# Projecting the queries of all eight head pairs in the second attention of a stacked block

## The chip, the cores and the metric

One Trainium2 chip, all 8 of its cores. Each core computes one of the 8 batch elements by itself (128 positions of 256 values, all weights shared), with no traffic between cores. The time is device microseconds of the slowest core for one launch. The float32 work of TensorE is done as two matmul records for each product, so the timeline counts twice as many records as the code has `mm` calls for float32 operands.

## The reference, cut to what matters

```python
x = x + tanh(g_xattn[0]) * L0_xattn(layernorm(x), ctx, ctx)       # 32 query heads
x = x + tanh(g_ffn[0])   * L0_ffn(layernorm(x))                   # int8-quantised SiLU FFN
x = x + tanh(g_xattn[1]) * L1_xattn(layernorm(x), ctx)            # the stage that is changed
x = x + tanh(g_ffn[1])   * L1_ffn(layernorm(x))                   # 4-bit weights, with LoRA

def L1_xattn(hidden_q, kv_c):       # 16 heads; K=128, D_CQ=192, R=64, D_C=64, 128 positions
    q_hk  = (hidden_q @ Wq.T).reshape(B, S, 16, 128)
    q_big = einsum('bshk,hkq->bshq', q_hk, w_kc_q)       # 192 wide
    q_big = rope(q_big);  kv_r = rope(kv_c)
    q_r = einsum('bshq,hqr->bhsr', q_big, W_qr)          # projected to 64
    k_r = einsum('bld,hdr->bhlr', kv_r, W_kr)
    attn = softmax(einsum('bhsr,bhlr->bhsl', q_r, k_r))
    ctx_c = einsum('bhsl,bld->bhsd', attn, kv_r)
    return einsum('bhsd,hkd->bhsk', ctx_c, w_kc_kv).reshape(B, S, 2048) @ Wo.T
```

The inputs come from `setup_inputs()` of the reference, which fixes seeds and scales; nothing in the kernel's timing depends on the values.

## The kernel before, in words

The kernel is one hand-ordered program per engine; every engine runs its list strictly in order, and semaphores tie the lists together. SP issues all loads at the start, one after the other (lines 305 to 361). The first attention and the first feed-forward run until some 34 us. The change lies in what follows, the second attention.

**Preparation.** `keys1` makes the 16 heads' rotated keys `krT`. `fold_out(h)` (PE, L979) multiplies `w_kc_kv` of a head with its slice of `Wo`, so that the attention's output needs one product per head pair; four heads share one PSUM bank and ACT's `fold_out(r)` (L511) takes a bank to `N2`, two pairs at a time. Heads 0 to 7 are folded in the gaps of the first feed-forward. Heads 8 to 15 are folded at L1339, inside the query stage. `fold_T(r)` (PE L1148, ACT L518) multiplies `W_qr` with the keys for four head pairs, `TGROUPS` = (2, 3) and (6, 7), and leaves "folded keys" `T` of 192 rows per head. `fold_T(0)` stands behind the last product of the first feed-forward, `fold_T(1)` behind the first `queries1`.

**Queries, by head pair n = 0 to 7.** `queries1(n)` on PE (`wq_s`), copied by ACT to `qT`; `big(n)` on PE (`kcq_s`) into bank 6 or 7; `rope(n)` on DVE (L836: one 512-wide multiplication, two 256-wide ones) into a ring of four buffers `qr` and a ring of three `tt`; POOL adds the two (L473), for n = 7 DVE does (`rope_sum`). Then there are two ways to the scores. For pairs 0, 1, 4, 5 (`Q_PAIRS`), `projected1` on PE (`wqrT_s`, 192 to 64), copied by ACT to `qpT`, and `scores1` with two products against `krT`. For pairs 2, 3, 6, 7 (`T_PAIRS`), `scores1` with four products of `qr` against `T`, and no projection.

**Softmax, by group g of heads** (`SGROUPS`: 4, 4, 4, 2, 2 heads). DVE `maximum1(g)` (L864 or L867, then the small L869), ACT `exp1(g)` (L628, one activation per head), DVE reciprocal `over_sums1(g)`, the multiplication with it on POOL for groups 0 and 1 (L485) and on DVE for 2 to 4 (`normalise1`), PE transposes `probs1(g)`, ACT copy, PE `values1(g)`, a copy to `cxT` (`contexts1`: ACT, for group 1 DVE at L926), PE `outputs1(g)` into bank 6.

**Beside it** the 4-bit weights of the second feed-forward are brought to float32: `up_scales(b)` and `down_scales(b)` (PE) spread the scales over a bank and DVE's `dequant_up(b)` (L889) and `dequant_down(b)` (L897) multiply. `up_scales(0)` needs `lu_ready` (three steps on DVE and POOL, L820, L465, L900) and `expand_ready`, ACT's cast at L642, which waits for the loads of `ex_in` and `rope_s` (`l_tables`).

The order of PE is written out at L1331 to L1390, DVE's at L899 to L932, ACT's at L641 to L672, POOL's at L467 to L488. POOL, after the addition for n = 2, waits for all small loads (L476) and copies two small tiles (L477, L479). PSUM is full: each of the 8 banks serves several stages, so a product often waits until another engine has read the bank.

Of the kernel before, what the change touches and what calls it, by code (L numbers as in the profile page):

```python
# [6 lines left out]
ALU = mybir.AluOpType  # L7
# [82 lines left out]
def stacked_ffn_attention_kernel(nc, x, ctx_kv, consts, shift_masks, expand, g_xattn, g_ffn, w1, w2, wkr, wqr, wqr_t, wo_t, kckv, wq_t, kcq, rope_q,  # L90
                                 up_a, up_b, dn_a, dn_b, b_up, b_dn, upq_t, dnq_t, scales, out):
    with ExitStack() as stack:  # L92
# [116 lines left out]
        l_w1, l_w2, l_kr, l_wqr, l_out = many("l_w1_", 2), sem("l_w2"), sem("l_kr"), sem("l_wqr"), many("l_out", 3)  # L209
        l_wq, l_kcq, l_wqrT, l_small = many("l_wq", NG), many("l_kcq", NG), sem("l_wqrT"), sem("l_small")  # L210
# [27 lines left out]
        krT_full, krT_ready, T_full, T_ready = sem("krT_full"), sem("krT_ready"), sem("T_full"), sem("T_ready")  # L238
# [4 lines left out]
        nm1_ready, exp1_done, rs1_ready, norm1_ready = sem("nm1_ready"), sem("exp1_done"), sem("rs1_ready"), sem("norm1_ready")  # L243
        qp_full, qp_ready = sem("qp_full"), sem("qp_ready")
# [25 lines left out]
        xT3_bank, xT4_bank = ([bank[i][:, 0:P] for i in pair] for pair in ((2, 1), (5, 2)))  # L270
# [10 lines left out]
        def score_of(k):  # L281

            g = [k in range(*r) for r in SGROUPS].index(True)
            at = k - SGROUPS[g][0]
            if k // 2 in T_PAIRS:
                return score_bank[g][:, at * P:(at + 1) * P]
            return (odd_bank if k % 2 else score_bank[g])[:, at // 2 * P:(at // 2 + 1) * P]
# [4 lines left out]
        ups_bank = [bank[i] for i in (6, 7, 5, 4)]  # L292
        dns_bank = bank[7]
# [7 lines left out]
        def _(sp):  # L301
# [38 lines left out]
            load(wqr_s[:], wqr, l_wqr)  # L340
# [27 lines left out]
        def _(pool):  # L368
# [93 lines left out]
            gp.tensor_scalar(w2c[:, 1], w2c[:, 0], 1.0 / QMAX, QEPS, ALU.mult, ALU.max).then_inc(w2_inverse, 1)  # L462
            power(2)
            pool.wait_ge(lu_rest_ready, 1)
            gp.tensor_copy(lu_part[:], lu_b[:]).then_inc(lu_part_ready, 1)  # L465
# [25 lines left out]
        def _(act):  # L491
# [25 lines left out]

            def fold_T(r):  # L518

                act.wait_ge(T_full, r + 1)  # L520
                dst = T[0:HALF, 4 * r:4 * r + 4, :].rearrange("p (a e) c -> p e a c", e=2)
                sc.copy(dst, PB[1 - r][0:HALF, :].rearrange("p (e a c) -> p e a c", e=2, a=2)).then_inc(T_ready, 1)  # L522
# [89 lines left out]
            fold_out(0)  # L612
            fold_out(1)
            fold_T(0)
# [5 lines left out]
            def projected1(i):  # L620
                act.wait_ge(qp_full, i + 1)
                sc.copy(qpT[:, i, :], qp_bank[:, i * P:(i + 1) * P]).then_inc(qp_ready, 1)
# [20 lines left out]
            queries1(0)  # L643
            fold_T(1)
            queries1(1)
            queries1(2)
            fold_out(2)
            fold_out(3)
            queries1(3)
            queries1(4)  # L650
            projected1(0)
            projected1(1)
            sc.activation(junk[:, 0:1], junk[:, 1:2], ACT.Exp)
            queries1(5)
            exp1(0)
            queries1(6)
            queries1(7)
            projected1(2)
            exp1(1)
            projected1(3)  # L660
            probs1(0)
            contexts1(0)
# [20 lines left out]
        def _(dve):  # L683
# [150 lines left out]

            rstd2 = inverse_root(2)
            def rope(n):  # L836
# [6 lines left out]
                if n >= QR_RING:  # L843
                    dve.wait_ge(s1_full, n - QR_RING + 1)
# [14 lines left out]
            def maximum1(g):  # L859
                k0, k1 = SGROUPS[g]  # L860
                n = k1 - k0
                dve.wait_ge(s1_full, k1 // 2)
                if k0 // 2 in T_PAIRS:
                    v.tensor_reduce(mx1[:, k0:k1], score_bank[g][:, 0:n * P].rearrange("p (h s) -> p h s", s=P), X, ALU.max).then_inc(max1_done, 2)  # L864
                else:
                    for e, b in enumerate((score_bank[g], odd_bank)):
                        v.tensor_reduce(mx1[:, k0 + e:k1:2], b[:, 0:n // 2 * P].rearrange("p (h s) -> p h s", s=P), X, ALU.max).then_inc(max1_done, 1)  # L867
                dve.wait_ge(max1_done, 2 * (g + 1))
                v.tensor_scalar(nm1[:, k0:k1], mx1[:, k0:k1], rstd2, -1.0, ALU.mult, ALU.mult).then_inc(nm1_ready, 1)  # L869
# [29 lines left out]
            dve.wait_ge(lu_part_ready, 2)  # L899
            v.scalar_tensor_tensor(lu_slots[:], lu_part[:], minus_w3, lu_b[:], ALU.mult, ALU.add).then_inc(lu_ready, 1)  # L900
            dequant_up(0)
            dequant_up(1)
            rope(0)
            rope(1)
            dequant_up(2)
# [6 lines left out]
            over_sums1(0)  # L912
            maximum1(1)
            rope(6)
            over_sums1(1)
            rope(7)
            maximum1(2)
            rope_sum(7)
            maximum1(3)
            maximum1(4)  # L920
            dequant_down(0)
            normalise1(2)

            k0, k1 = SGROUPS[1]
            dve.wait_ge(pv1_full, 2)
            v.tensor_copy(cxT[:, k0 // 2:k1 // 2, :], score_bank[1][:, 0:(k1 - k0) // 2 * P].rearrange("p (a s) -> p a s", s=P)).then_inc(cxT_ready[1], 1)  # L926
            dequant_down(1)
            normalise1(3)
# [33 lines left out]
        def _(pe):  # L962
# [185 lines left out]
            def fold_T(r):  # L1148

                if r == 0:  # L1150
                    pe.wait_ge(l_wqr, 16)
                for a, p in enumerate(TGROUPS[r]):
                    for hf in range(2):
                        for e in range(2):
                            rows = slice(64 * e, 64 * e + 64)
                            ins = mm(bank[6 - 2 * r + e][0:HALF, (2 * a + hf) * P:(2 * a + hf + 1) * P], wqr_s[rows, 2 * r + a, hf * HALF:(hf + 1) * HALF], krT[rows, p, :])
                ins.then_inc(T_full, 1)

# [59 lines left out]
            fold_T(0)  # L1218
# [5 lines left out]
            def queries1(n):  # L1224
                if n % 2 == 0:
                    pe.wait_ge(l_wq[n // 2], 16)
                if n >= 4:
                    pe.wait_ge(ql_ready, n - 1)
# [8 lines left out]
            def big(n):  # L1237
# [26 lines left out]
            def scores1(n):  # L1264
                g = [2 * n in range(*r) for r in SGROUPS].index(True)
                if n in (4, 6):
                    pe.wait_ge(ql_ready, n + 3 if n == 4 else NR)
                if n == 4:
                    pe.wait_ge(exp1_done, 1)
                if g == NSG - 1:  # L1270
                    pe.wait_ge(qp_ready, len(Q_PAIRS))
                if n in T_PAIRS:
                    pe.wait_ge(T_ready, T_PAIRS.index(n) // 2 + 1)
                    pe.wait_ge(qr_ready[n], 1)
                    for e in range(2):
                        for hf in range(2):
                            ins = mm(score_of(2 * n + e), qr[n % QR_RING][0:HALF, e, hf * P:(hf + 1) * P],
                                     T[0:HALF, 2 * T_PAIRS.index(n) + e, hf * P:(hf + 1) * P], hf == 0, hf == 1)
                else:
                    i = Q_PAIRS.index(n)  # L1280
                    pe.wait_ge(qp_ready, i + 1)
                    for e in range(2):
                        rows = slice(64 * e, 64 * e + 64)
                        ins = mm(score_of(2 * n + e), qpT[rows, i, :], krT[rows, n, :])
# [250 lines left out]
```

## Time and profile before

| | us |
|---|---|
| median of 3 runs | 94.77 |
| lowest and highest | 92.13, 95.13 |
| the profiled execution's own time | 92.67 |
| its span on the slowest core (core 1) | 90.9 |
| span of cores 0 to 7 | 89.6, 90.9, 90.9, 89.6, 90.7, 89.6, 89.6, 89.6 |
| busy on core 1: PE, DVE, ACT, POOL | 80.7, 60.9, 45.3, 32.5 |
| granted TensorE clock, every core | 1.000 |

The span runs from a core's first to its last instruction; the execution's time has 1.77 us around it. PE is TensorE's matmuls, PEld its weight loads, DVE is VectorE, ACT ScalarE, POOL GpSimd, SP the engine that issues the loads. A timeline merges successive records of one kind; the bracket at the end of a line tells how long the engine had stood idle before it and what ended that. Matmuls are pipelined, so a line's busy time reaches some 0.1 to 0.15 us into the next one; differences of start times tell what a step costs PE.

### The profile page before, as it was taken

Reading aid. Unit: us, or ns where it says so; the run is one execution under the profiler, and the core shown is the slowest. Engines: PE = TensorE matmul, PEld = TensorE weight load, DVE = VectorE, ACT = ScalarE, POOL = GpSimd, SP = SyncE. Lnnn points to the kernel's source line nnn. Section 1 sums busy time; section 2 is a strip of 40 time slices with the busy share of each in tenths; the row PEclk is TensorE's granted clock in tenths of the full one; section 3 lists DMA queues with packets and bytes.
Section 4 is the critical chain, followed back from the end, with each engine's and each line's share of the span. In section 5 each row is a group of like instructions: output and inputs, shape, how many; then the busy total and the mean of one; then the engine's idle time right before and its main releaser. Section 6 shows DMA issues by size and latency. Waiting matters only on the chain.

```text
span 90.9 us, 1857 instructions; the slowest of 8 cores (89.6 to 90.9 us)
## 1 busy us (share of the span) xinstructions
PE 80.7 (89%) x673; PEld 59.4 (65%) x673; DVE 60.9 (67%) x158; ACT 45.3 (50%) x130; POOL 32.5 (36%) x70
## 2 busy tenths in 40 slices
PE   4987889989959996895999899999899989899990
PEld 4854554418736754692688688988594656688880
DVE  1389999897999979681358856796778942770011
ACT  5015444899995969028621162488299350206100
POOL 6195510688758100540025492554930000200000
PEclk9999999999999999999999999999999999999999
DMA  1499886999999999999986200000000000000011
GB/s 41 82 201 226 303 243 135 357 291 257 279 318 341 335 312 294 248 238 336 346 229 202 115 11 0 0 0 7 0 0 0 0 0 0 7 0 0 0 30 31
DMA packets 5397, 13.21 MB, mean 145 GB/s; under 512 B 1390, under 2 KB 2478, under 8 KB 5004
## 3 DMA queue, kind: packets, MB, share of 16 engines
q1 hardware_dynamic: 5388, 13.10, 50.3%
q8 instruction: 5, 0.08, 0.4%
q14 instruction: 4, 0.03, 0.1%
HBM read 12.97 MB, written 0.13 MB: 144 GB/s over the span
## 4 chain that ended last, share of the span: by engine, by line
PE 29%; SPq 22%; DMA 20%; issue 15%; DVE 5%; POOL 3%; ACT 2%; POOLq 1%
SPq L303 22%; DMA rope_s<-in_rope_q 20%; PE PB L964 19%; PE PA L964 10%; DVE arena L848 2%; DVE arena L850 1%; POOL arena L473 1%; DVE arena L889 1%; POOL arena L485 1%; ACT T L522 1%; POOL tb L487 1%; POOLq L92 1%; ACT ex L642 1%; ACT arena L618 0%; DVE yo L959 0%
## 5 line engine op out<-in xcount | busy, mean ns | idle before, releaser
L473 POOL TENSOR_TENSOR arena<-arena 96x512 f32<-96x512 f32 x7 | 8.9, 1266 | 8.4 <-DVE arena L850 8.3
L374 POOL TENSOR_TENSOR rv<-rv,neghalf 128x1 f32<-128x1 f32 x4 | 2.3, 566 | 21.9 <-DVE rv L698 21.9
L848 DVE TENSOR_TENSOR arena<-PB,rope_s 96x512 f32<-96x512 f32 x8 | 5.5, 686 | 6.7 <-PE PB L964 6.7
L964 PE MATMUL PA<-xT,wq_s 128*128 128x128 f32 x64 | 8.7, 281 | 0.4 <-DVE xT L831 0.4
L964 PE MATMUL PB<-arena,kcq_s 128*96 128x128 f32 x64 | 8.7, 279 | 0.0
L964 PEld LDWEIGHTS PA<-xT,wq_s 128*128 128x128 f32 x64 | 7.7, 191 | 1.1 <-issue 0.9
L964 PEld LDWEIGHTS PB<-arena,kcq_s 128*96 128x96 f32 x64 | 7.3, 163 | 1.1 <-issue 1.0
L964 PE MATMUL PB<-at 128*128 128x256 f32 x12 | 5.3, 629 | 1.2 <-DVE at L722 1.2
L628 ACT ACTIVATE arena<-PA,nm,rv 128x128 f32<-128x128 f32 x10 | 4.5, 460 | 3.4 <-DVE nm L869 3.3
L850 DVE TENSOR_TENSOR arena<-PB,rope_s 96x256 f32<-96x256 f32 x16 | 5.9, 410 | 0.0
L967 PE MATMUL PA<-cst,arena 128*128 128x128 f32 x38 | 5.5, 281 | 0.0
L964 PE MATMUL PB<-x 128*128 128x256 f32 (+1 forms) x18 | 5.5, 386 | 0.0
L964 PE MATMUL PA<-arena 48*128 48x128 bf16 (+2 forms) x72 | 4.4, 236 | 0.9 <-ACT arena L506 0.5
L964 PEld LDWEIGHTS PB<-at 128*128 128x128 f32 x12 | 3.9, 333 | 2.1 <-DVE at L722 1.2
L967 PEld LDWEIGHTS PA<-cst,arena 128*128 128x128 f32 x38 | 4.1, 141 | 1.6 <-ACT arena L533 0.8
L959 DVE SCALAR_TENSOR_TENSOR yo<-PB,rv,xb 128x128 f32<-128x128 f32 x2 | 0.7, 351 | 6.4 <-PE PB L964 6.4
L526 ACT ACTIVATE arena<-PA 128x1024 f32<-128x1024 f32 x4 | 4.0, 1022 | 2.0 <-PE PA L964 2.0
L964 PEld LDWEIGHTS PA<-arena 48*128 48x128 bf16 (+1 forms) x72 | 2.3, 93 | 3.8 <-issue 2.0
L618 ACT COPY arena<-PA 128x256 f32<-128x256 f32 x8 | 2.9, 374 | 3.7 <-PE PA L964 3.7
L746 DVE TENSOR_REDUCE mx<-PA 128x8 f32<-128x1024 f32 x4 | 4.7, 1216 | 0.0
L425 POOL TENSOR_SCALAR arena<-arena,w1c 128x256 f32<-128x256 f32 x9 | 4.4, 497 | 0.3
L964 PE MATMUL PB<-arena 128*128 128x128 f32 x32 | 4.3, 281 | 0.0
(247 smaller groups left out, 197.0 us busy)
## 6 DMA issues: line engine op xcount, KB each, us to landing
wq_s<-in_wq_t SPq DMA_DIRECT2D x4, 512.0 KB, 17.0
kcq_s<-in_kcq SPq DMA_DIRECT2D x4, 384.0 KB, 19.2
wo_s<-in_wo_t SPq DMA_DIRECT2D x2, 512.0 KB, 12.4
wo_s<-in_wo_t SPq DMA_DIRECT2D x1, 1024.0 KB, 11.4
arena<-in_upq_t SPq DMA_DIRECT2D x1, 1024.0 KB, 17.8
arena<-in_dnq_t SPq DMA_DIRECT2D x1, 1024.0 KB, 15.6
arena<-in_w SPq DMA_DIRECT2D x1, 768.0 KB, 7.9
w_rows<-in_w SPq DMA_DIRECT2D x1, 704.0 KB, 11.3
```

Of the source, the lines that this page charges most:

```text
L303: sp.dma_start(dst, src).then_inc(s, 16)
L374: gp.tensor_tensor(rv[n][:, 1:2], rv[n][:, 0:1], neghalf[:], ALU.pow).then_inc(ln_pow, 1)
L425: gp.tensor_scalar(w1_in[:, k, :], w1_in[:, k, :], w1c[:, 2, k:k + 1], MAGIC, ALU.mult, ALU.add).then_inc(w1q_ready, 1)
L473: gp.tensor_tensor(qr[n % QR_RING][0:HALF], qr[n % QR_RING][0:HALF], tt[n % TT_RING][0:HALF], ALU.add).then_inc(qr_ready[n], 1)
L526: sc.activation(PT[:, 2 * kp:2 * kp + 2, :].rearrange("p k c -> p (k c)"), PA[kp % 2][:], ACT.Exp, scale=SC0).then_inc(exp0_done, 1)
L618: sc.copy(qT[:, 2 * n:2 * n + 2, :], rope_stack(query_bank[n][:, 0:2 * P])).then_inc(ql_ready, 1)
L628: ins = sc.activation(P1[:, k, :], score_of(k), ACT.Exp, bias=nm1[:, k:k + 1], scale=rv[2][:, 4:5], accum_out=rs1[:, k:k + 1])
L746: v.tensor_reduce(mx0v[:, kp // PAIRS, :, kp % PAIRS, :], PA[kp % 2][:].rearrange("p (e g s) -> p e g s", e=2, s=P), X, ALU.max).then_inc( ...
L848: v.tensor_tensor(dst, q, cos.unsqueeze(1).broadcast_to([HALF, 2, 2 * P]), ALU.mult)
L850: ins = v.tensor_tensor(other[:, :, a * P:(a + 1) * P], q[:, :, (1 - a) * P:(2 - a) * P], rope_s[0:HALF, 1, a].unsqueeze(1).broadcast_to([ ...
L964: return nc.tensor.matmul(out_, lhsT, rhs, start=start, stop=stop, skip_group_check=True)
L967: return nc.tensor.transpose(out_, in_, ident)
```

## The change

All eight pairs take the way of the projection. `fold_T`, the tile `T`, the load `wqr` and their semaphores go. The load `wqr_t` now holds all 16 heads and comes in two halves of 384 KB: the first behind `wq` group 2, the second behind `wq` group 3. `qpT` has eight slots; the bank for projections is reused modulo 4. Projections 0 to 5 are copied by ACT, 6 and 7 by DVE. `fold_out` of heads 8 to 15 moves to where `fold_T(0)` stood, ahead of the transposes of `xh3`, with banks 6 and 7 instead of 5 and 4; ACT takes its four banks in one row. The odd heads' scores get a bank per group (5, 3, 5, 7, 0) instead of bank 5 for all, and the last `queries1` use bank 2 alone. `contexts1` of groups 0 and 1 are both done by DVE. On POOL the cast to `lu_part` comes ahead of `power(2)` and waits for `xh3_ready`; on DVE the product that ends `lu_slots` comes ahead of `inverse_root(2)`. The cast at L642 comes behind ACT's first `queries1` copy. The orders of PE, ACT and DVE are rewritten:

```diff
-TGROUPS = ((2, 3), (6, 7))
-T_PAIRS = [n for g in TGROUPS for n in g]
-Q_PAIRS = [n for n in range(NR) if n not in T_PAIRS]
+QP_ACT = 6
...
-        query_bank = [bank[i] for i in (0, 1, 2, 3, 2, 3, 2, 3)]
+        query_bank = [bank[i] for i in (0, 1, 2, 3, 2, 2, 2, 2)]
-        qp_bank, odd_bank = bank[4], bank[5]
+        qp_bank, odd_bank = bank[4], [bank[i] for i in (5, 3, 5, 7, 0)]
-        fold_bank = [bank[i] for i in (5, 4, 5, 4)]
+        fold_bank = [bank[i] for i in (5, 4, 6, 7)]
-        ups_bank = [bank[i] for i in (6, 7, 5, 4)]
-        dns_bank = bank[7]
+        ups_bank = [bank[i] for i in (5, 4, 5, 4)]
+        dns_bank = bank[5]
...
-            load(wqr_s[:], wqr, l_wqr)
             load_wq(0)
...
             load_kcq(1)
-            load(wqrT_s[:], wqr_t, l_wqrT)
             load_wq(2)
+            load(wqrT_s[:, 0:H1 // 2], wqr_t[:, 0:H1 // 2], l_wqrT[0])
             load_kcq(2)
             load_wq(3)
+            load(wqrT_s[:, H1 // 2:H1], wqr_t[:, H1 // 2:H1], l_wqrT[1])
             load_kcq(3)
... POOL
-            power(2)
             pool.wait_ge(lu_rest_ready, 1)
+            pool.wait_ge(xh3_ready, 1)
             gp.tensor_copy(lu_part[:], lu_b[:]).then_inc(lu_part_ready, 1)
+            power(2)
... ACT
-            fold_out(0)
-            fold_out(1)
-            fold_T(0)
+            for r in range(4):
+                fold_out(r)
+            queries1(0)
             act.wait_ge(l_tables, 32)
             sc.copy(ex[EXB:P]..., ex_in[EXB:P]).then_inc(expand_ready, 1)
             [queries1, projected1, exp1, probs1, now:]
+            queries1(1) queries1(2) queries1(3) queries1(4) projected1(0) queries1(5)
+            projected1(1) queries1(6) projected1(2) (table of Exp) queries1(7) projected1(3)
+            exp1(0) projected1(4) projected1(5) exp1(1) probs1(0) exp1(2) probs1(1) exp1(3) exp1(4) ...
... DVE
-                    dve.wait_ge(s1_full, n - QR_RING + 1)
+                    dve.wait_ge(qp_full, n - QR_RING + 1)
             [order, now:]
+            dequant_up(0) dequant_up(1) rope(0) dequant_up(2) rope(1) dequant_up(3) rope(2) rope(3)
+            rope(4) maximum1(0) rope(5) over_sums1(0) rope(6) maximum1(1) rope(7) rope_sum(7)
+            projected1(6) maximum1(2) projected1(7) over_sums1(1) maximum1(3) contexts1(0)
+            maximum1(4) normalise1(2) contexts1(1) dequant_down(0) normalise1(3) dequant_down(1)
+            normalise1(4) dequant_down(2) dequant_down(3)
... PE
             pe.wait_ge(krT_ready, 2)
-            fold_T(0)
+            for h in range(8, H1):
+                fold_out(h)
             pe.wait_ge(xh3_ready, 1)
...
+                if n == 7:
+                    pe.wait_ge(cxT_ready[0], 1)          # in scores1
             [order, now:]
+            queries1(0) queries1(1) queries1(2) up_scales(0) up_scales(1) big(0) queries1(3)
+            up_scales(2) big(1) up_scales(3) queries1(4) big(2) projected1(0) queries1(5) big(3)
+            projected1(1) scores1(0) queries1(6) big(4) projected1(2) scores1(1) queries1(7) big(5)
+            projected1(3) scores1(2) big(6) projected1(4) scores1(3) big(7) projected1(5) probs1(0)
+            scores1(4) projected1(6) scores1(5) projected1(7) scores1(6) values1(0) scores1(7)
+            probs1(1) outputs1(0) values1(1) down_scales(0) probs1(2) outputs1(1) down_scales(1)
+            probs1(3) probs1(4) values1(2) values1(3) values1(4) down_scales(2) outputs1(2)
+            down_scales(3) outputs1(3) outputs1(4) keep_warm(1, bank[3])
```

## Rows read from the trace of the kernel before

**Rows 1.** The page's first line: span of the slowest core, and the range.

```profile
span 90.9 us, 1857 instructions; the slowest of 8 cores (89.6 to 90.9 us)
```

**Rows 2.** PE's timeline, core 1: start us, busy us, engine, line, operation, count.

```profile
34.24 1.15 PE L964 MATMUL PB<-krT,wqr_s 64*96 64x128 f32 x16
36.17 0.44 PE L967 MATMUL PA<-cst,xh 128*128 128x128 f32 x2 [0.78 <-DVE xh L827]
37.05 1.13 PE L964 MATMUL PA<-xT,wq_s 128*128 128x128 f32 x8 [0.43 <-DVE xT L831]
...
42.25 0.60 PE L964 MATMUL PB<-lu_slots,ex 30*128 30x512 bf16 x2 [1.05 <-ACT T L522]
42.78 1.95 PE L964 MATMUL PB<-wo_s,kckv_s 128*64 128x256 f32 x16
...
51.25 1.11 PE L964 MATMUL PB<-arena,kcq_s 128*96 128x128 f32 x8
52.29 0.66 PE L964 MATMUL PB<-arena,wqrT_s 96*64 96x128 f32 x8
52.88 0.37 PE L964 MATMUL PA<-krT,qpT 64*128 64x128 f32 x1
...
53.30 1.16 PE L964 MATMUL PA<-xT,wq_s 128*128 128x128 f32 x8
...
55.69 1.16 PE L964 MATMUL PA<-T,arena 96*128 96x128 f32 x8
...
68.52 1.14 PE L964 MATMUL PB<-N,arena 128*128 128x257 f32 x4
69.58 0.65 PE L964 MATMUL PA<-arena,KRt 128*64 128x256 f32 x4
...
70.52 0.66 PE L967 MATMUL PA<-cst,arena 128*128 128x128 f32 x4
...
76.43 0.59 PE L964 MATMUL PA<-x 128*128 128x256 f32 x2
```

**Rows 3.** The same view on core 4, its transposes of xh3.

```profile
36.47 0.44 PE L967 MATMUL PA<-cst,xh 128*128 128x128 f32 x2 [0.78 <-DVE xh L827]
```

**Rows 4.** ACT's timeline, core 1.

```profile
40.28 0.61 ACT L642 CAST ex<-ex_in 32x512 bf16<-32x512 f32 x1 [3.83 <-DMA rope_s<-in_rope_q]
...
51.37 0.27 ACT L622 COPY qpT<-PB 128x128 f32<-128x128 f32 x1 [1.52 <-PE PB L964]
...
58.13 0.46 ACT L628 ACTIVATE arena<-PA,nm,rv 128x128 f32<-128x128 f32 x1 [3.09 <-DVE nm L869]
```

**Rows 5.** DVE's timeline, core 1.

```profile
57.42 0.67 DVE L869 TENSOR_SCALAR nm<-mx,rv 128x4 f32<-128x4 f32 x1
...
62.07 0.69 DVE L848 TENSOR_TENSOR arena<-PB,rope_s 96x512 f32<-96x512 f32 x1 [0.70 <-PE PB L964]
62.67 0.74 DVE L850 TENSOR_TENSOR arena<-PB,rope_s 96x256 f32<-96x256 f32 x2
...
70.38 0.42 DVE L926 COPY arena<-PA 128x256 f32<-128x256 f32 x1
70.72 0.68 DVE L897 SCALAR_TENSOR_TENSOR arena<-arena,PB 128x512 f32<-128x512 int32 x1
```

**Rows 6.** POOL's timeline, core 1.

```profile
53.17 0.34 POOL L477 COPY lu_a<-lu_a 128x192 f32<-128x192 f32 x1
...
56.80 1.26 POOL L473 TENSOR_TENSOR arena<-arena 96x512 f32<-96x512 f32 x1 [1.70 <-DVE arena L850]
...
64.72 1.04 POOL L485 TENSOR_TENSOR arena<-arena,rs 128x512 f32<-128x512 f32 x1
```

**Rows 7.** Windows: busy of PE, PEld, DVE, ACT, POOL, PEclk, DMA share, GB/s.

```profile
35.00:40.00 5.00, 3.78 (x41) 3.10 (x38) 3.97 (x13) 1.45 (x5) 2.20 (x3) 1.00 1.03 250
```

**Rows 8.** SP's timeline: the issue of the last small load.

```profile
37.21 0.60 SPq L303 DMA_DIRECT2D tb<-in_b_dn  x1
```

**Rows 9.** DMA issues, 37.1 to 37.4 us: KB each, us to landing.

```profile
tb<-in_b_dn SPq DMA_DIRECT2D x1, 128.0 KB, 13.8
```

More of the change, by code:

```diff
@@ L87, with stacked_ffn_attention_kernel @@
 DNB = 4
-def stacked_ffn_attention_kernel(nc, x, ctx_kv, consts, shift_masks, expand, g_xattn, g_ffn, w1, w2, wkr, wqr, wqr_t, wo_t, kckv, wq_t, kcq, rope_q,
+def stacked_ffn_attention_kernel(nc, x, ctx_kv, consts, shift_masks, expand, g_xattn, g_ffn, w1, w2, wkr, wqr_t, wo_t, kckv, wq_t, kcq, rope_q,
                                  up_a, up_b, dn_a, dn_b, b_up, b_dn, upq_t, dnq_t, scales, out):
@@ L268, in stacked_ffn_attention_kernel @@
         gate_at = [bank[i][:, 0:b - a] for i, (a, b) in enumerate(GPARTS)]
-        xT3_bank, xT4_bank = ([bank[i][:, 0:P] for i in pair] for pair in ((2, 1), (5, 2)))
+        xT3_bank, xT4_bank = ([bank[i][:, 0:P] for i in pair] for pair in ((2, 1), (1, 2)))
         xqT_bank = [bank[i].bitcast(F16)[:, 0:P] for i in (2, 3)]
@@ L651, in _ @@
             projected1(0)
+            queries1(5)
             projected1(1)
+            queries1(6)
+            projected1(2)
             sc.activation(junk[:, 0:1], junk[:, 1:2], ACT.Exp)
-            queries1(5)
+            queries1(7)
+            projected1(3)
             exp1(0)
-            queries1(6)
-            queries1(7)
-            projected1(2)
+            projected1(4)
+            projected1(5)
             exp1(1)
-            projected1(3)
             probs1(0)
-            contexts1(0)
             exp1(2)
@@ L833, in _ @@
             variance_eps(2)
+            dve.wait_ge(lu_part_ready, 2)
+            v.scalar_tensor_tensor(lu_slots[:], lu_part[:], minus_w3, lu_b[:], ALU.mult, ALU.add).then_inc(lu_ready, 1)
             rstd2 = inverse_root(2)
@@ L903, in _ @@
             rope(0)
+            dequant_up(2)
             rope(1)
-            dequant_up(2)
             dequant_up(3)
@@ L912, in _ @@
             over_sums1(0)
+            rope(6)
             maximum1(1)
-            rope(6)
+            rope(7)
+            rope_sum(7)
+            projected1(6)
+            maximum1(2)
+            projected1(7)
             over_sums1(1)
-            rope(7)
-            maximum1(2)
-            rope_sum(7)
             maximum1(3)
+            contexts1(0)
             maximum1(4)
+            normalise1(2)
+            contexts1(1)
             dequant_down(0)
[L922 to L926, printed above, removed]
+            normalise1(3)
             dequant_down(1)
-            normalise1(3)
             normalise1(4)
@@ L1146, in down_scales0 @@
                 ins.then_inc(w2s_full, 1)
[L1148 to L1157, printed above, removed]
             def keys1():
@@ L1264, in scores1 @@
             def scores1(n):
-                g = [2 * n in range(*r) for r in SGROUPS].index(True)
-                if n in (4, 6):
-                    pe.wait_ge(ql_ready, n + 3 if n == 4 else NR)
+                if n == 2:
+                    pe.wait_ge(ql_ready, 4)
                 if n == 4:
+                    pe.wait_ge(ql_ready, NR)
                     pe.wait_ge(exp1_done, 1)
[L1270 to L1284, printed above, removed]
+                if n == 6:
+                    pe.wait_ge(exp1_done, 2)
+                    pe.wait_ge(qb_taken, NR)
+                if n == 7:
+                    pe.wait_ge(cxT_ready[0], 1)
+                pe.wait_ge(qp_ready, min(n + 1, QP_ACT))
+                if n >= QP_ACT:
+                    pe.wait_ge(qp_ready_dve, NR - QP_ACT if n == NR - 1 else n - QP_ACT + 1)
+                for e in range(2):
+                    rows = slice(64 * e, 64 * e + 64)
+                    ins = mm(score_of(2 * n + e), qpT[rows, n, :], krT[rows, n, :])
                 ins.then_inc(s1_full, 1)
             def probs1(g):
-                pe.wait_ge(norm1_ready, g + 1)
+                if g < POOL_NORMS:
+                    pe.wait_ge(norm1_ready, g + 1)
+                else:
+                    pe.wait_ge(norm1_ready_dve, g - POOL_NORMS + 1)
                 k0, k1 = SGROUPS[g]
@@ L1331, in _ @@
             queries1(0)
-            pe.wait_ge(n2_ready, 2)
-            fold_T(1)
             queries1(1)
             queries1(2)
-            pe.wait_ge(T_ready, len(TGROUPS))
             up_scales(0)
             up_scales(1)
-            for h in range(8, H1):
-                fold_out(h)
-            pe.wait_ge(up_dequant, 1)
             big(0)
@@ L1386, in _ @@
             values1(4)
+            down_scales(2)
             outputs1(2)
+            down_scales(3)
             outputs1(3)
```

117 lines of the change are left out of this document (57 added, 60 removed).

## The prediction

> **What bounds the kernel now.** I read the page's first line, then PE's timeline, then those of ACT, DVE and POOL for the same stretch. The span is 90.9 us on the slowest core and 89.6 on the fastest [rows 1]; the execution's own time is 92.67, so 1.77 us lie around the span. From 36 us on PE runs almost without a hole, and the reader is to see that in the brackets: it waits 0.78 for xh3, 0.43 for its transposed copy and 1.05 for ACT's copy of folded keys at 42.25, and behind that only pieces under 0.4 until 76.43 [rows 2]. So from 42 to 76 us PE's list is the bound, and each product taken from it counts until some other engine is late. The 1.05 us is a late load: ACT can't cast `ex` before 40.28, and the copy stands behind it in ACT's queue [rows 4]. The fastest cores don't have this wait; it is most of the 1.3 us between cores.
>
> **What the change takes from PE.** Steps by differences of starts, or busy time less the 0.15 us that it reaches into the next line.
> - `fold_T(0)` and (1): 1.15 busy each, 1.0 net [rows 2]. Only the second stands on the path; the first is in front of the xh3 wait. Gain 1.0.
> - `fold_out` 8 to 15: 1.95 busy, 1.9 net, moved into that gap. It would run from 34.24 to 36.15, and the transposes start at 36.17 today [rows 2]. It fits exactly, gain 1.9; a cover shorter by x costs x. ACT takes all four fold banks by some 37.0, before the first query copy.
> - Four scores against T, 1.16 busy, 1.0 net each, become a projection (52.29 to 52.88: 0.59) and a score (52.88 to 53.30: 0.42) [rows 2]: 4 x (1.01 - 1.0) = 0.04 more.
> - The 1.05 wait. T is gone, but the cast now stands in front of `up_scales(0)` all the same. PE gets there at 37.05 + three queries of 1.0 = 40.05. With 384 KB of `wqr` no longer ahead in the queue, at the 250 GB/s of that stretch [rows 7], the tables come 1.5 us earlier: cast 38.8 to 39.4. The wait goes on the late cores; on the others there is none to win.
>
> Sum on core 1: 1.0 + 1.9 + 1.05 - 0.04 = 3.9 us, if PE stays without a hole. It does not, and the rest of the working is on that.
>
> **PE's new list, replayed.** Queries 1.0, big 1.0 (51.25 to 52.29), scales 0.3, projection 0.6, score 0.4, four transposes 0.5, values 0.6, outputs of four products 1.05 [rows 2]. That gives: up_scales(0) 40.05, big(0) 40.6, big(1) 42.8, big(2) 45.2, projected(0) 46.2, big(3) 47.8, projected(1) 48.9, big(4) 50.9, projected(2) 51.9, big(5) 53.9, projected(3) 55.0, big(6) 56.0, projected(4) 57.0, scores(3) 57.6, big(7) 58.0, projected(5) 59.1, probs(0) 59.65, scores(4) 60.2. A rope lasts 1.35 on DVE [rows 5] and starts 1.15 behind the start of its big; the addition is 1.26 on POOL [rows 6]. Up to 57 us everything is there in time. projected(0) needs the fourth `dequant_up`: DVE reaches it behind rope(1) (44.0 to 45.3) and takes 0.68, as at 70.72 [rows 5], so it is done at 46.0, with 0.2 to spare.
>
> Then DVE's queue gets in front.
> 1. exp(0) stands behind the copy of projection 3 on ACT: 55.0 + 0.7 = 55.7, copy 0.27, then four heads of 0.46 [rows 4]. `over_sums1(0)` waits for it until 57.9, and rope(6), whose operand is there at 57.1, is queued behind: 58.05 to 59.4.
> 2. POOL adds pair 6 from 59.5 to 60.7, so projected(6) starts at 60.8. DVE's `maximum1(1)` ends with the small L869. That took 0.67 beside an addition of POOL (57.42, until 58.09; the addition ended at 58.06) where three others took 0.23 [rows 5, 6]; a second one was held the same way. Here it falls into the addition of pair 6 and ends at 60.75. rope(7) to 62.1, `rope_sum(7)` to 62.8, copy of projection 6 to 63.05. projected(7) on PE waits from 61.8 to 63.1: **1.3 us**.
> 3. scores(6) 63.7, values(0) 64.1 to 64.7. scores(7) waits for `contexts1(0)`, as its bank is that context's. On DVE stand ahead of it `maximum1(2)`, a copy, `over_sums1(1)` and `maximum1(3)`; the last L869 falls into POOL's normalising of group 1 (1.04) [rows 6], 64.5 to 65.5; the copy (0.42) [rows 5] ends at 65.9. PE waits **1.25 us**.
> 4. probs(1) 66.4, outputs(0) 66.9, values(1) 67.95, down_scales(0) 68.55, probs(2) 68.9, outputs(1) 69.4, down_scales(1) 70.35, probs(3) 70.7. probs(4) needs `normalise1(4)`, which DVE does behind `dequant_down(1)`, which waits for down_scales(1): 70.85 + 0.65 (L897) + 0.5 (a 256-wide pass, 0.42 as L926's, and a reciprocal) = 72.0 [rows 5]. PE waits **1.05 us**.
> 5. values(2) 72.3, values(4) 72.95 (ACT's last copy), down_scales(2) 73.25, outputs 2 to 4 in 2.0 and a scale of 0.3: PE reaches the warm-up product at 75.75, today at 76.43 [rows 2]. Behind it nothing is changed.
>
> These waits give back 3.6 us, against some 0.6 of small waits of today that go: 3.9 + 0.6 - 3.6, with roundings of 0.2, is 0.7 us on core 1. Core 4 begins the stage at 36.47, 0.3 later [rows 3], and becomes the slowest, at 90.9 - 0.7 + 0.3 = 90.5. Time 92.67 - 0.4 = **92.3 us**. A core that had its tables in time wins nothing or loses 0.6.
>
> **Bounds of what the trace doesn't show.**
> - POOL's cast to `lu_part` now runs beside DVE's two copies of the transposed xh3 from PSUM. No copy from PSUM beside POOL is in the trace; rope's product, which also reads PSUM, took 0.69 at 62.07 beside POOL [rows 5], as always. I take 0, the nearest. The other end is L869's way, held until the cast ends at 37.25: +0.6. The Trainium skill, SBUF — State Buffer, section Who interferes with whom, says that copies can enter a mode that takes the port pair shared with GpSimd, and the one that comes second blocks fully; if these copies count among them the time would be 92.9.
> - The same L869 next to POOL's normalising may be not held: -0.6 in step 3.
> - ACT's copies and DVE's of projections: 0.27 [rows 4]; two on DVE, at 0.2 to 0.42 each: -0.1 to +0.3.
> - The first half of `wqr_t` is needed at 46.2. Between the tables (38.8) and its end are `kcq` group 1, `wq` group 2 and itself, 384 + 512 + 384 KB, 5.1 us at 250 GB/s [rows 7]: 43.9. I take no wait; at a load pace a third slower it would cost 0.2. What stands behind it is needed later by more than it comes later.
>
> **Rivals.**
> - A: DVE keeps up. If PE's holes of steps 2 and 3 are not there, 2.55 us come back: 89.8. For it: they come from 1.0 us of queueing at one reciprocal and two held L869, which other timing would avoid. Against: DVE's order is fixed, and the steps are serial.
> - B: the small loads. POOL, behind the addition of pair 2, waits for all small loads (L476). Today the copies start at 53.17 [rows 6], long after the last of them, issued at 37.21, lands at 51.0 [rows 8, 9]. In the new order POOL is there at 49.0, so it will wait. The addition of pair 3 then ends at landing + 0.6 + 1.26 = 52.9; projected(3) needs it at 55.0. It decides from a landing at 53.1, one to one: slower than before from 53.5, by over 2% from 55.4. At 55.5 the time would be 92.3 + 2.4 = 94.7. Against: the loads are 2 us ahead and the bytes in front of them are unchanged.
> - C: the tables stay late (the change doesn't do what it says for the late cores). If they land at 40.26 as now, the cast ends at 40.9, up_scales(0) waits 0.85 on core 1, whose own end was 0.3 ahead: 92.9.
> - D: TensorE's clock. It is granted in full, 1.00 [rows 7], through waits of 0.78 and 0.43 and, later, of 1.05 [rows 2]; the new waits are 1.3 and 1.25, close together. If it fell to 1.2 GHz behind them for 5 us, 2.5 us would be lost: 94.8. No row here shows a fall.
>
> **How the numbers follow.** My forecast 0.47, A 0.24, B 0.08, C 0.08, held copies 0.05, D 0.08. The likeliest gives 92.3, its own range 91.4 to 93.2. A reaches down to 89.8, B and D up to 94.8; leaving 2 in 10 out, 90.1 to 94.6. This is against the profiled 92.67. The median of the runs shown is 94.77, 2.1 above it, the lowest 92.13, 0.5 below; what lifts single runs of before can lift those of after, so the range's upper end is kept wide. Two per cent, about what a measurement of this kernel can tell from no change, are 1.85 us. Faster: A and 0.02 of the forecast's own spread, 0.26. Slower: D and most of B, 0.14. Same: the rest, 0.60.
>
> **What would show it.** Right: no wait of PE between the first feed-forward's last product and xh3's transposes but 0.1 us; up_scales(0) near 40.1 on all cores, and the cores' spans within 0.5 us of each other; PE idle of about a microsecond each ahead of projected(7), scores(7) and probs(4), released by DVE; rope(6) held behind a reciprocal; the warm-up product near 75.7. Wrong: PE without holes from 58 to 73 (A), POOL's addition of pair 3 ending behind 55 (B), a wait for ACT's cast at up_scales(0) (C), a clock under 1.00 (D), DVE's first copy of xT3 at 37.2 (held copies).

## The result, and the profile after

The changed kernel takes 94.01 us (median of 4 runs, 93.58 to 94.47), before 93.63 (4 runs, 92.13 to 95.13). The ratio is 1.0206, 95% interval 1.013 to 1.0282: slower by about 2%, where I forecast 0.4% faster. The ratio compares only executions that count as fast, and 94.77 and 95.13 of the kernel before are not among them, so it is above the ratio of the two medians. In a later run of the same kernel (after_again, below) it was 1.0208 (1.0148 to 1.0268).

The first view is that of the cores: span and mean granted clock.

```profile
core 0: 89.4 us, clock 1.000
core 1: 92.2 us, clock 0.963
core 2: 90.7 us, clock 0.981
core 3: 91.7 us, clock 0.963
core 4: 89.6 us, clock 1.000
```

```profile
PEclk9999999999999999999999999999555999999999
```

In the profiled execution of the kernel before, every core had 1.000, and the spans were 89.6 and, with the late tables, up to 90.9. After, two cores keep the full clock and take 89.4 and 89.6; six lose some of it (I call this a fall of the clock), and the longest of these sets the time. The page's slice row of core 1 shows three slices at half. The windows of the stretch in which it happens (columns as in [rows 7]), core 0 first, then core 1:

```profile
60.00:65.00 5.00, 2.92 (x34) 1.72 (x31) 4.73 (x15) 4.18 (x17) 1.50 (x3) 1.00 0.01 3
65.00:70.00 5.00, 4.94 (x28) 2.97 (x28) 3.45 (x10) 3.00 (x12) 0.45 (x1) 1.00 0.00 0
```

```profile
60.00:65.00 5.00, 2.92 (x33) 1.73 (x31) 4.78 (x15) 4.13 (x17) 1.50 (x3) 0.93 0.02 3
65.00:70.00 5.00, 5.00 (x17) 2.81 (x17) 1.84 (x6) 2.45 (x10) 0.50 (x1) 0.50 0.00 0
```

Both are busy for 2.92 of 5 us in the first window, with the same pauses. Then core 1 gets 0.50, that is 1.2 of 2.4 GHz, and does 17 matmul records in the time in which core 0 does 28. In windows of one microsecond core 1 has 0.64 from 64 to 65, 0.50 in each of the six up to 71 and 0.95 in the next: it ran at half for some 6.8 us. The Trainium skill, TensorE: Matmul & The Clock Gate, Part 1: The HAM clock gate, names two states of this gate, 1.2 and 2.4 GHz; the trace agrees with 0.50 in each whole microsecond inside the fall.

PE's timeline of core 0, whose clock is full, with the lines that answer to [rows 2]:

```profile
34.23 1.95 PE L959 MATMUL PB<-wo_s,kckv_s 128*64 128x256 f32 x16
36.10 0.44 PE L962 MATMUL PA<-cst,xh 128*128 128x128 f32 x2
36.98 2.92 PE L959 MATMUL PA<-xT,wq_s 128*128 128x128 f32 x24 [0.43 <-DVE xT L819]
39.83 0.60 PE L959 MATMUL PB<-lu_slots,ex 30*128 30x512 bf16 x2
...
62.35 0.66 PE L959 MATMUL PB<-arena,wqrT_s 96*64 96x128 f32 x8 [1.14 <-DVE qpT L889]
...
64.94 0.37 PE L959 MATMUL PB<-krT,qpT 64*128 64x128 f32 x1 [0.93 <-DVE arena L894]
...
65.37 0.66 PE L962 MATMUL PA<-cst,arena 128*128 128x128 f32 x4
65.86 1.03 PE L959 MATMUL PB<-N,arena 128*128 128x257 f32 x4
66.82 0.65 PE L959 MATMUL PA<-arena,KRt 128*64 128x256 f32 x4
67.41 0.38 PE L959 MATMUL PB<-lu_slots,ex 30*128 30x512 bf16 x1
...
70.88 0.44 PE L962 MATMUL PB<-cst,arena 128*128 128x128 f32 x2 [0.95 <-DVE arena L869]
...
74.95 0.59 PE L959 MATMUL PA<-x 128*128 128x256 f32 x2
```

The folds fill the gap ahead of xh3's transposes (36.10) to a tenth of a microsecond, and the wait for T is gone. The three pauses, 1.14 ahead of projected(7), 0.93 ahead of scores(7) and 0.95 ahead of probs(4), stand where the replay put them, released by the instructions of DVE that it named. The products from 65.37 on once more, on core 1 with the fallen clock:

```profile
65.72 1.11 PE L962 MATMUL PA<-cst,arena 128*128 128x128 f32 x4
66.63 1.92 PE L959 MATMUL PB<-N,arena 128*128 128x257 f32 x4
68.48 1.12 PE L959 MATMUL PA<-arena,KRt 128*64 128x256 f32 x4
69.53 0.60 PE L959 MATMUL PB<-lu_slots,ex 30*128 30x512 bf16 x1
...
77.77 0.59 PE L959 MATMUL PA<-x 128*128 128x256 f32 x2
```

From one line to the next, 0.91, 1.85 and 1.05 us, where core 0 takes 0.49, 0.96 and 0.59. The warm-up product comes 2.8 us later than on core 0 and the span is 2.8 us longer: all of the difference between the cores is made in this stretch. The fall does not begin at one point on all cores: core 1's begins at 64.3, in the second pause, core 3's at 63.0, behind the first pause and ahead of the second.

DVE's and POOL's timelines of core 0 show why the pauses are there.

```profile
36.54 0.49 DVE L819 COPY xT<-PA 128x128 f32<-128x128 f32 x2 [0.31 <-PE PA L962]
...
57.20 0.18 DVE L862 RECIPROCAL rs<-rs 128x4 f32<-128x4 f32 x1 [1.32 <-ACT arena L618]
57.31 0.69 DVE L839 TENSOR_TENSOR arena<-PB,rope_s 96x512 f32<-96x512 f32 x1
...
59.35 0.68 DVE L857 TENSOR_SCALAR nm<-mx,rv 128x4 f32<-128x4 f32 x1
...
64.00 0.56 DVE L857 TENSOR_SCALAR nm<-mx,rv 128x2 f32<-128x2 f32 x1
64.48 0.41 DVE L894 COPY arena<-PA 128x256 f32<-128x256 f32 x1
```

```profile
36.03 1.04 POOL L461 CAST lu_part<-lu_b 126x1024 bf16<-126x1024 f32 x1 [6.45 <-DVE xh L815]
...
49.60 0.34 POOL L474 COPY lu_a<-lu_a 128x192 f32<-128x192 f32 x1 [0.87 <-DMA tb<-in_b_dn]
...
58.73 1.27 POOL L470 TENSOR_TENSOR arena<-arena 96x512 f32<-96x512 f32 x1 [0.24 <-DVE arena L841]
...
63.50 1.04 POOL L482 TENSOR_TENSOR arena<-arena,rs 128x512 f32<-128x512 f32 x1 [3.50 <-DVE rs L862]
```

DVE stands 1.32 us at the reciprocal, with rope(6) behind it. The small operations at 59.35 and 64.00 (0.68 and 0.56, where 0.23 is usual) end with POOL's addition (60.00) and POOL's normalising (64.54), as forecast. The two copies of xT3 from PSUM (36.54) ran beside POOL's cast (36.03 to 37.07) at 0.49 for both. In the kernel before, where POOL was idle beside them, they took the same:

```profile
36.61 0.49 DVE L831 COPY xT<-PA 128x128 f32<-128x128 f32 x2 [0.15 <-PE PA L967]
```

So they were not held; of the two ends I gave, 0 was the right one. The Trainium skill, VectorE: DVE Perf Modes, Why PSUM operands drop a tier, says that a PSUM operand keeps an instruction out of the mode that reads through two ports; the trace agrees, by this pair beside POOL.

### The profile page after: what moved, and what is told of

Read it like the earlier page. It is cut to its first block, busy times and chain, and to the rows that moved or that the text cites. A ratio compares the mean times of both kernels' runs of the same rounds, so it can differ in the third digit from the quotient of the medians.

```text
span 92.2 us, 1831 instructions; the slowest of 8 cores (89.4 to 92.2 us)
## 1 busy us (share of the span) xinstructions
PE 81.9 (89%) x657; PEld 58.4 (63%) x657; DVE 61.8 (67%) x164; ACT 44.1 (48%) x129; POOL 33.4 (36%) x70
## 4 chain that ended last, share of the span: by engine, by line
PE 47%; issue 18%; DVE 14%; ACT 13%; POOL 3%; DMA 2%; POOLq 1%; DVEq 0%
PE PB L959 26%; PE PA L959 18%; ACT W1T L530 3%; DMA x<-in_x 2%; ACT arena L517 2%; ACT arena L618 2%; DVE arena L839 1%; DVE mx L855 1%; DVE arena L841 1%; ACT L553 1%; PE PA L967 1%; POOL arena L482 1%; ACT arena L503 1%; ACT arena L558 1%; POOL tb L484 1%
## 5 line engine op out<-in xcount | busy, mean ns | idle before, releaser
L962 PE MATMUL PA<-cst,arena 128*128 128x128 f32 x38 | 6.6, 315 | 0.0
L959 PE MATMUL PB<-arena,wqrT_s 96*64 96x128 f32 x64 | 5.3, 285 | 1.1 <-DVE qpT L889 1.1
L962 PEld LDWEIGHTS PA<-cst,arena 128*128 128x128 f32 x38 | 4.6, 157 | 2.2 <-issue 1.1
L959 PE MATMUL PB<-N,arena 128*128 128x257 f32 x16 | 5.3, 461 | 0.0
L885 DVE SCALAR_TENSOR_TENSOR arena<-arena,PB 128x512 f32<-128x512 int32 x4 | 2.8, 688 | 3.7 <-PE PB L959 3.7
L959 PEld LDWEIGHTS PB<-arena,wqrT_s 96*64 96x64 f32 x64 | 3.4, 136 | 2.3 <-DVE arena L848 1.3
```

The costliest lines, as they stand in the source:

```text
L885: v.scalar_tensor_tensor(WD[:, at], dnq[:, at], -7.5, dns_bank, ALU.add, ALU.mult).then_inc(dn_dequant, 1)
L959: return nc.tensor.matmul(out_, lhsT, rhs, start=start, stop=stop, skip_group_check=True)
L962: return nc.tensor.transpose(out_, in_, ident)
```

## The experiments

Theory: the three pauses of PE give back what the change took from its list, and a pause of over a microsecond makes the clock fall on a part of the cores, which turns a small gain into a loss. Rivals: the fall belongs to the stage, or to something of the changed kernel; or the pauses are the loss by themselves. All ratios are to the kernel before.

**fill_both.** Spare products fill two of the pauses. `keep_warm(n, bank)` does n float32 products, 256 wide, into a bank that nobody reads then:

```diff
             scores1(5)
+            keep_warm(2, bank[6])
             projected1(7)
...
             values1(0)
+            keep_warm(1, bank[6])
+            mm(bank[6][:, 0:P], x0[:, 0:P], x0[:, 0:P])
             scores1(7)
```

> The changed kernel with three spare products on PE, two ahead of projected(7) and one and a half ahead of scores(7), into bank 6, which nobody reads then. Theory 'holes': the clock falls because PE pauses twice within 4 us, so here it stays at 1.00 on all cores, every span lies between 89.3 and 90.2 us as on the changed kernel's cores 0 and 4, and the ratio to before is 0.975 to 0.99. Rival 'stage': the fall belongs to the load on the chip at this time and not to the pauses, so cores still show 0.96 to 0.98 and spans up to 92, ratio 1.01 to 1.03. Rival 'pauses themselves': the pauses and not the clock carry the loss; then nothing changes at all, as the spare products end where the pauses end.

Measured: 91.30 us (12 runs, 91.18 to 91.92), ratio 0.9912 (0.9879 to 0.9945). All eight clocks are 1.000, spans 89.2 to 89.5. The useful work is the same and starts at the same time, so 2.7 us of 94.0 were the clock. Both rivals fall; the ratio is just above the 0.975 to 0.99 that I gave. This is also what the change is worth without the fall: 0.9%.

**fill_first** and **fill_second** have only the one or the other of the two edits.

> Only the two spare products ahead of projected(7); the pause of 0.93 us ahead of scores(7) stays. Theory 'holes', if one pause is not enough: clock 1.00, spans as with both filled, ratio 0.98 to 0.99. If the second pause alone suffices: a part of the cores still falls, from 65 us on, ratio 1.00 to 1.02. Rival 'stage': as the changed kernel, 1.02.

> Only the spare products ahead of scores(7); the pause of 1.14 us ahead of projected(7) stays. Theory 'holes', if one pause is not enough: clock 1.00, ratio 0.98 to 0.99. Core 3 of the changed kernel fell at 63.5, before the second pause, so I expect some cores to fall here, from 63 us on, and a ratio between 0.99 and 1.02. Rival 'stage': 1.02.

fill_first: 91.40 us (10 runs, 91.24 to 92.2), ratio 0.9919 (0.9881 to 0.9958), clock full on all cores in all ten. The view of the waits, core 0 (us in total, times, longest), and the spare products in the timeline:

```profile
PE PB L962 <- DVE arena L869: 0.9, 1, 0.9
PE PB L959 <- DVE arena L894: 0.9, 1, 0.9
```

```profile
61.05 1.13 PE L959 MATMUL PB<-x 128*128 128x256 f32 x4
62.27 0.66 PE L959 MATMUL PB<-arena,wqrT_s 96*64 96x128 f32 x8
```

So the pauses of 0.93 and 0.95 us can stay. fill_second, where the 1.14 stays: 93.97 us (10 runs, 91.3 to 94.13), ratio 0.9979 (0.9891 to 1.0066), whose interval is wide because it rests on two of the ten. Only one, 91.3 us, was without a fall; in the other nine 1 to 3 cores fell. In the profiled one it is a single core of eight (the others have 89.3 to 89.6 and 1.000), and that core sets the time:

```profile
core 2: 92.3 us, clock 0.963
```

The pause of 1.14 ahead of projected(7) is enough for the loss by itself, that of 0.93 ahead of scores(7) is not. It adds to it, though: with both, 3 to 8 cores fall in an execution.

**order_dve.** Is the pause needed at all? Three neighbours exchanged in DVE's list:

```diff
-            over_sums1(0)
             rope(6)
+            over_sums1(0)
...
-            maximum1(3)
             contexts1(0)
+            maximum1(3)
...
-            dequant_down(1)
             normalise1(4)
+            dequant_down(1)
```

> Three exchanges in DVE's list and nothing else: over_sums(0) behind rope(6), contexts(0) ahead of maximum(3), normalise(4) ahead of dequant_down(1). By the replay rope(6) comes 0.8 earlier and projected(7) 0.6 earlier, contexts(0) 0.4 to 0.5 earlier, the third pause of 0.95 goes. Theory: PE's three pauses become 0.5, 0.5 and 0.1, the cores whose clock stays full have a span of 87.9 to 88.5 (89.4 in the changed kernel), and fewer cores fall or none; ratio 0.96 to 0.98. Rival: POOL, which normalises group 0 between two additions, then becomes late by as much, and the span without a fall is 89.0 or more.

Measured: 88.93 us (6 runs, 88.87 to 89.11), ratio 0.9646 (0.9607 to 0.9684), spans 86.9 to 87.2, and no fall in any of the six (clocks of 0.998 and more). That is better than the 87.9 I expected. PE's waits from 34 us on, core 6, in full:

```profile
PE PB L959 <- DVE arena L894: 0.5, 1, 0.5
PE PA L959 <- DVE xT L819: 0.4, 1, 0.4
PE PA L959 <- ACT xT L663: 0.2, 1, 0.2
```

Of the three pauses one of 0.53 is left. This version beats both kernels, and the rival (POOL late by as much) falls.

**order_one** and **order_last** have only the first and only the last exchange.

> The changed kernel with only the first exchange, over_sums(0) behind rope(6). Theory: the first pause goes from 1.14 to under 0.5 us and with it the clock's fall; the other two stay, so spans are 89.4 less 0.7 = 88.6 to 88.9 on all cores, ratio 0.98. If the sum of pauses counts and not the first, clocks of 0.96 to 0.98 stay on some cores.

> The changed kernel with only the last exchange, normalise(4) ahead of dequant_down(1). The third pause of 0.95 us goes, the first two stay. Theory: it gives 0.9 us on every core (88.5 where the clock is full), and the clock falls as often as in the changed kernel, so the slowest core is at 90.0 to 91.3 and the ratio at 0.99 to 1.00. If the third pause had a part in the fall, the clocks are 1.00 and the ratio is 0.975.

order_one: median 92.15 us (10 runs, 90.69 to 92.18); in nine of the ten 1 to 3 cores fell, and the tenth is the one of 90.69. Where the clock is full the span is 88.7 to 88.9, 0.7 less than the changed kernel, as expected. But the fall is still there, in the profiled execution on cores 0 and 3 (90.4 and 90.3, clock 0.981). Core 0's waits:

```profile
PE PB L959 <- DVE arena L894: 1.1, 1, 1.1
PE PB L962 <- DVE arena L869: 0.9, 1, 0.9
```

With the first pause gone PE comes earlier to scores(7), waits 1.14 instead of 0.93 there, and the fall comes behind that, at 64.5 to 64.7. So my expectation that the fall goes with the first pause was wrong: a pause of 1.14 at scores(7) does it as well as one at projected(7). In order_last (5 runs, median 92.77, 91.61 to 92.89) the full clock gives 88.1 to 88.2, 1.2 less than the changed kernel where 0.9 was expected, and cores 1 to 3 fall to 0.981 at 89.7 to 89.8. All five executions have fallen cores, 2 to 8 of them. The third pause is not needed for the fall, but costs its time.

**The kernel before, by itself.** It was measured beside the experiments, in 59 executions. In 51 of them every clock is above 0.99, and they take 91.4 to 93.9 us. In the other 8 one core has fallen, seven times to 0.982 and once to 0.964, and they take 94.4 to 96.7 us. So the fall is not new with the change: it came in one execution of seven, on one core, and comes now in every one (12 of 12, with after_again below), on 3 to 8 cores. No trace of such an execution of the kernel before is kept, so where in it the clock falls is not known.

**before_pauses** and **before_pauses_3** put pauses into the kernel before, with nothing of the change. They wait for what is ready a microsecond later; the second has the line with cxT_ready as well:

```diff
             scores1(5)
+            pe.wait_ge(max1_done, 6)
             values1(0)
+            pe.wait_ge(cxT_ready[0], 1)
             scores1(6)
             probs1(1)
+            pe.wait_ge(exp1_done, 3)
             scores1(7)
```

> The kernel before with nothing of the change, but two waits added to PE's list: ahead of values(0) for maximum(2) of DVE, some 1.0 us, and behind probs(1) for exp(2) of ACT, some 0.8 us. Theory 'holes': the clock falls to 1.2 GHz on a part of the cores behind them without anything of the change; those cores are 2 to 4.5 us longer than before, cores whose clock stays at 1.00 some 1.8 us. Rival 'the change': the fall needs something of the changed kernel (its many narrow products of 64 columns), so the clock stays at 1.00 everywhere and the span is 1.8 us longer, no more.

> before_pauses with one wait more, behind values(0) for the context copy of group 0, some 0.5 us: pauses of 1.25, 0.5 and 0.7 within 5 us. before_pauses had two executions near 93.7 and two near 97.2, and its trace is of one near 93.6 with a clock of 1.00. Theory 'holes': the 3.5 us between them are the clock; here more cores fall, and the trace shows cores at 0.96 to 0.98 whose span is 1.5 to 3 us over those at 1.00 (which are 92.0). Rival: in the kernel before the clock doesn't fall whatever PE pauses, all eight at 1.00 and spans within 0.5 us of each other.

before_pauses: pauses of 1.25 and 0.71. Two executions, 93.56 and 93.96, have full clocks and most spans at 91.4, 1.8 over the kernel before, as expected (ratio 1.0178, 1.0082 to 1.0273), and the first is the profiled one, so on all eight cores 1.25 passed. In the other two, 97.06 and 97.3, one core has 0.982 and a span of 95.3 and 95.5, 4 us over the rest. As the kernel before has such executions without any added pause, this left the case open. before_pauses_3: pauses of 1.25 and 0.47; the third is 0.17 on core 7, whose clock is full, where 0.7 was expected. Four executions, 94.7 to 99.64, ratio 1.0351 (1.0236 to 1.0466), each with 2 to 4 fallen cores, where the kernel before, measured beside it, has one fallen core in 2 of 11. Cores, and the windows of core 6:

```profile
core 5: 91.5 us, clock 0.999
core 6: 92.9 us, clock 0.982
```

```profile
60.00:65.00 5.00, 3.77 (x36) 2.98 (x34) 3.65 (x11) 2.74 (x11) 3.85 (x5) 1.00 0.00 0
65.00:70.00 5.00, 4.51 (x24) 4.06 (x24) 1.47 (x4) 3.18 (x13) 0.50 (x1) 0.66 0.00 0
```

Cores 2 and 6 fell with nothing of the change in the kernel, at the same place in the stage, and are 1.4 us over their neighbours. (Core 3, at 92.4, has a full clock and a wait of 0.6 for T instead.) The rival that the fall needs something of the change is out. Where in the stage the cores of before_pauses fell is not known.

**folds_back** is order_dve with heads 8 to 15 folded in the query stage again:

```diff
             pe.wait_ge(krT_ready, 2)
-            for h in range(8, H1):
-                fold_out(h)
...
             queries1(2)
+            for h in range(8, H1):
+                fold_out(h)
             up_scales(0)
... ACT
-            for r in range(4):
+            for r in range(2):
                 fold_out(r)
...
             queries1(2)
+            fold_out(2)
+            fold_out(3)
             queries1(3)
```

> order_dve with the folding of heads 8 to 15 put back into the query stage (behind queries(2), ahead of up_scales(0)), ACT's last two fold copies behind the third query copy. By the term of the prediction it costs 1.9 us: spans of 88.9 to 89.1 against 87.0 to 87.2. And it opens a pause of 1.9 us ahead of xh3's transposes, a longer one than those that made the clock fall, directly followed by one of 0.43. Theory 'holes': some cores show a fall behind 36 us and are up to 3 us longer again. Rival: a pause this early, with short dense products around it, costs nothing, clocks 1.00.

Measured: 92.24 us (11 runs, 92.16 to 93.47), ratio 1.0068 (1.0007 to 1.0129), with fallen cores in all eleven. In the profiled one cores 3 and 4 kept their clock, at 88.8 and 88.6: the fold's place is worth 1.7 us, forecast 1.9. The other six fell to 0.981 and are at 90.2 to 90.5. Core 0's timeline and windows:

```profile
36.13 0.41 PE L964 MATMUL PA<-cst,xh 128*128 128x128 f32 x2 [1.75 <-DVE xh L817]
36.98 4.55 PE L961 MATMUL PA<-xT,wq_s 128*128 128x128 f32 x24 [0.44 <-DVE xT L821]
```

```profile
30.00:35.00 5.00, 4.37 (x40) 2.50 (x39) 4.30 (x10) 4.17 (x16) 0.00 (x0) 1.00 0.97 318
35.00:40.00 5.00, 3.43 (x17) 3.25 (x18) 3.74 (x13) 1.37 (x5) 2.83 (x3) 0.73 1.05 261
```

Three queries, begun at full clock and done for the most part at half, take 4.55 us of PE instead of 2.92. The fall follows the pause to another stage, and so the folds were doing two jobs there: work in a free gap, and cover for the clock.

**load_ahead** is order_dve with 384 KB put back ahead of the tables:

```diff
+            load(wqrT_s[:, H1 // 2:H1], wqr_t[:, H1 // 2:H1], l_wqrT[1])
             load_wq(0)
...
             load_wq(3)
-            load(wqrT_s[:, H1 // 2:H1], wqr_t[:, H1 // 2:H1], l_wqrT[1])
             load_kcq(3)
```

> order_dve with the second half of wqr_t loaded ahead of wq group 0, where wqr was: 384 KB more ahead of the tables. By the prediction (step on the 1.05 us) the tables land 1.3 to 1.5 us later, ACT's cast of ex ends at 39.3 to 40.9, and up_scales(0), due at 39.9, waits up to 1.0 us on the late cores and not at all on others: spans spread from 87.0 to 88.0, ratio to before 0.965 to 0.975. Rival: the order of loads doesn't matter, all cores as order_dve.

Measured: 90.21 us (4 runs, 90.15 to 92.9), ratio 0.9791 (0.9722 to 0.9859); spans of the profiled one 87.7, 87.0, 86.9, 87.8, 87.2, 86.9, 87.1, 88.4. Core 7, ACT and PE:

```profile
40.50 0.61 ACT L633 CAST ex<-ex_in 32x512 bf16<-32x512 f32 x1 [2.01 <-DMA rope_s<-in_rope_q]
```

```profile
41.21 0.59 PE L959 MATMUL PB<-lu_slots,ex 30*128 30x512 bf16 x2 [1.34 <-issue]
```

The order of loads counts, for 1.3 us on the slowest core; I gave up to 1.0. In the profiled execution PE waits at this place on three cores (0.7, 0.7 and 1.34) and not on the others, all at full clock. In the one of 92.9 core 7 has 0.981 and a span of 91.1, so here too a fall can come; no trace of it is kept. In the changed kernel all eight cores cast ex at 38.4 to 38.7, right behind the query copy, and none waits for the load.

**after_again** is the changed kernel once more.

> The changed kernel itself once more, for the share of executions with a fallen clock and for its ratio on the chip of the other runs. With a fall on the slowest core in nearly every execution: 93.6 to 94.5, ratio 1.01 to 1.025, and a rare execution near 91.3, as fill_both.

Measured: 93.93 us (8 runs, 93.61 to 94.54), ratio 1.0208 (1.0148 to 1.0268); none of the eight was near 91.3. All eight have fallen cores, 3 to 8 of them, the profiled one four.

**order_dve_warm** has `keep_warm(1, bank[6])` ahead of scores1(7) in order_dve.

> order_dve with one spare product into bank 6 ahead of scores(7), where its longest pause behind the first feed-forward is left (0.5 us). The product takes 0.53, so nothing is won and 0.1 us at most is lost: 88.9 to 89.1. If the fastest state of order_dve still hid falls, this would be faster by over 0.3.

Measured: 89.06 us (4 runs), ratio 0.9689 (0.9619 to 0.9758), clocks 1.000. Nothing is left there to be won.

## Why the prediction was wrong

Point by point.

- What is taken from PE: right. The folds end at 36.16 on core 1, the forecast gave 36.15; up_scales(0) starts at 39.83 on core 0 and 39.88 on core 1, forecast 40.05 for core 1. The term of 1.9 for the folds measures 1.7 (folds_back). The late tables' 1.05 us went as forecast, and load_ahead brings back up to 1.34.
- The replay: the three pauses are there, at their places, with their releasers, 1.14, 0.93 and 0.95 against 1.3, 1.25 and 1.05. Their sum is 3.0 against 3.6. projected(3) came at 54.5 on core 1 and not at 55.0 (the stage began 0.2 earlier, a big that is followed by a projection costs 0.96 where I took 1.0, and the rest is rounding). From there on PE comes to the three pauses 0.6, 0.7 and 1.0 us ahead of the replay, and DVE, which gained on it too, ends them 0.75, 1.0 and 1.1 us ahead. PE reaches the warm-up product at 74.95 on core 0, where the forecast of 75.75 for core 1 makes 75.7.
- Where the clock is full, the forecast of 90.5 us for the slowest span was 0.9 too high: it is 89.6, and the ratio with the pauses filled is 0.9912 against 0.996. The shorter list is most of it; the 0.3 us that I added for core 4 did not come either, as its transposes of xh3 start at 36.22, only 0.06 behind core 1's.
- The step that failed is rival D, TensorE's clock, which I left out of the sum and gave 0.08. I argued from waits of 0.78, 0.43 and 1.05 us at full clock that 1.3 and 1.25 would most likely pass too. They did not: 6 of 8 cores fell in the profiled execution and 4 of 8 in after_again's, and one is enough, as the slowest core is the time. 92.3 - 0.9 + 2.8 is 94.2, measured 94.0. The price that I gave, 2.5 us, is near the 2.8 of core 1 in part by luck: I took half of 5 us, and the clock was low for 6.8. A sign of it stood in the rows shown: 94.77 and 95.13 of the kernel before lie where its later executions with a fallen core lie (94.4 to 96.7) and where none with full clocks does (up to 93.9). I wrote that something lifts single runs and did not ask what; that these two were falls as well is inferred from the times alone.
- Held copies, small loads and late tables came out as the likeliest case had them. The copies were not held, the tables were not late, and POOL waits 0.87 us for the small loads (49.60), but its addition of pair 3 ends at 51.4, 3 us ahead of projected(3), and nothing is lost. A, DVE keeping up, is not what happened, but order_dve shows that three exchanges make it nearly so, and that this is worth 2.4 us.

Open is why equal pauses make one core fall and not its neighbour, in one execution and not the next, and whether a pause counts by itself or by what lies around it: 0.93 and 0.95 with the clock full in ten runs, 1.14 with falls in nine of ten, but also 1.34 at full clock on core 7 of load_ahead, and 1.25 followed by 0.71 at full clock on all eight cores of before_pauses.

## What to carry to other kernels

When products are taken from a TensorE that is the bound, replay the queues of the other engines: here 3.9 us left PE's list on a core with late tables, by the forecast's sum, and 3.0 came back as pauses, each behind an instruction that only stood in the wrong order in DVE's queue. A pause of about a microsecond in a dense stage is not priced by its length: count the chance that one of eight cores then runs at half clock, and fill it with a spare product or remove it. Where a profile's cores differ in span, look at their clocks before looking for a cause in the work.

## What I had not expected of the hardware

- TensorE's clock fell to 0.50 behind a pause of 1.14 us (order_one, fill_second) and behind one of 1.75 followed by 0.44 (folds_back), on 1 to 6 of 8 cores with the same instructions; in these profiles it cost 1.3 to 2.9 us of span. Two spare products, 1.13 us of PE's time, prevented it in all of fill_first's runs.
- Nearly all cores that fell in the changed kernel show one of two mean clocks, 0.981 or 0.963. In its profiled execution the first are 1.3 to 1.6 us longer than core 0, the second 2.3 to 2.8.
- 384 KB ahead in the load queue moved ACT's cast by 1.4 to 2.0 us on three cores of eight (40.50 against 38.50 in order_dve on core 7), and by 0.6 or less on the others.
